# Second stage of a graph and expert network: SiLU in one function, the output bias on VectorE, the first and last tile outside the loop, the padding beside the last scatter

**Profiler page.** The page is one execution under the profiler, slowest core; times in us unless marked ns, Lnnn a source line. Parts: engine busy times, 40 slices in busy tenths (PEclk is TensorE's granted clock), DMA queues, the critical chain, the costliest instruction groups (busy, mean ns, idle before and its releaser), DMA issues.

```text
span 1803.7 us, 37556 instructions
## 1 busy us (share of the span) xinstructions
PE 1610.8 (89%) x10749; PEld 1197.6 (66%) x10797; DVE 1360.9 (75%) x4269; ACT 1124.8 (62%) x2442; POOL 602.9 (33%) x645
## 2 busy tenths in 40 slices
PE   3789889988988988989999884599999999999997
PEld 2456565566656656656666553488888888888886
DVE  2588999899899899888988867366666666666665
ACT  1566666666666657667766543366666666666665
POOL 1223353354244344323312323133333333333333
PEclk9889889889988988989998886799999999999999
DMA  5211221231232122111200321343333333333333
GB/s 155 70 53 39 86 89 54 71 106 37 78 100 75 48 92 89 47 60 60 72 5 33 111 87 48 97 61 60 59 59 59 59 59 59 59 59 59 59 59 59
DMA packets 91937, 121.40 MB, mean 67 GB/s; under 512 B 9664, under 2 KB 70976, under 8 KB 91846
## 3 DMA queue, kind: packets, MB, share of 16 engines
q1 hardware_dynamic: 56262, 75.09, 13.8%
q0 software_dynamic: 27136, 36.81, 12.2%
q10 hardware_dynamic: 8448, 8.39, 1.4%
HBM read 66.62 MB, written 53.65 MB: 67 GB/s over the span
## 4 chain that ended last, share of the span: by engine, by line
PE 78%; DVE 14%; ACT 2%; issue 2%; DMA 2%; SPq 1%; POOL 1%; POOLq 0%; ACTq 0%; DVEq 0%
PE bank L861 20%; PE bank L773 12%; PE bank L879 11%; PE bank L793 10%; PE bank L808 4%; PE bank L763 3%; PE bank L755 3%; PE bank L708 3%; DVE top L1037 2%; PE bank L790 2%; DVE top L1053 2%; PE bank L837 2%; DVE xn L1041 2%; PE bank L876 2%; PE bank L816 2%
## 5 line engine op out<-in xcount | busy, mean ns | idle before, releaser
L861 PE MATMUL bank<-xt,f1h 128*128 128x256 f16 x2304 | 382.5, 273 | 1.6 <-DVE xt L1222 1.6
L551 POOL DMA_INDIRECT out<-whx,tsel x144 | 224.5, 1559 | 446.1 <-ACT whx L670 343.6
L861 PE MATMUL bank<-xt,late 128*128 128x256 f16 x1152 | 314.6, 273 | 0.0
L1235 DVE SCALAR_TENSOR_TENSOR S<-S 128x256 f32<-128x256 f32 x288 | 122.5, 425 | 169.5 <-ACT S L654 164.8
L861 PEld LDWEIGHTS bank<-xt,f1h 128*128 x2304 | 225.8, 98 | 28.5 <-issue 2.0
L879 PE MATMUL bank<-f2h,xn 128*128 x1152 | 213.7, 274 | 0.0
L653 ACT ACTIVATE S<-bank,bsel 128x256 f32<-128x256 f32 x288 | 136.6, 474 | 87.2 <-PE bank L861 80.9
L773 PE MATMUL bank<-whx,S 128*128 128x256 f32 x704 | 182.8, 406 | 1.2 <-ACT S L617 0.6
L879 PE MATMUL bank<-late,xn 128*128 x576 | 157.0, 273 | 0.0
L773 PEld LDWEIGHTS bank<-whx,S 128*128 128x128 f32 x704 | 138.4, 206 | 22.9 <-issue 4.0
L1237 DVE SCALAR_TENSOR_TENSOR S<-bank,bsel,S 128x256 f32<-128x256 f32 x288 | 139.4, 484 | 10.2
(11 more groups left out here) (283 smaller groups left out, 3733.1 us busy)
## 6 DMA issues: line engine op xcount, KB each, us to landing
pay<-rows SPq DMA_DIRECT2D x74, 265.0 KB, 2.8
adj<-in_adj SPq DMA_DIRECT2D x16, 1024.0 KB, 7.7
late<-in_f SPq DMA_DIRECT2D x24, 512.0 KB, 4.1
low_d<-late SPq DMA_DIRECT2D x24, 256.0 KB, 4.4
xin<-in_x SPq DMA_DIRECT2D x11, 512.0 KB, 5.3
out<-xr ACTq DMA_DIRECT2D x11, 512.0 KB, 2.9
late<-low_d SPq DMA_DIRECT2D x8, 512.0 KB, 7.9
late<-in_x SPq DMA_DIRECT2D x5, 512.0 KB, 5.5
```

The lines of the kernel that those rows point to most:

```text
L551: eng.indirect_dma_start(out, bass.IndirectOffsetOnAxis(tsel[:, q, s:s + 1], 0), ys[q][:, s, :], None, compute_op=ALU.add).then_inc(s_add, 16)
L861: ins = eng.matmul(pmm[c][:, half * SLOTS:(half + 1) * SLOTS], w[:, bass.ds(e, 1), k, f:f + P].rearrange("p e f -> p (e f)"), gxh[v][:, s, ...
L1235: eng.scalar_tensor_tensor(th[c], th[c], 1.0, z1[c], ALU.add, ALU.mult).then_inc(s_silu, 1)
```

**Old kernel.**

| | before |
|---|---|
| median of 3 runs | 1808.22 us (1806.38 to 1808.38) |
| profiled execution, its own time | 1805.85 us |
| its span | 1803.7 us |
| PE busy | 1610.8 us, 89% |
| PE weight loads | 1197.6 us, 66% |
| DVE busy | 1360.9 us, 75% |
| ACT busy | 1124.8 us, 62% |
| POOL busy | 602.9 us, 33% |
| mean granted TensorE clock | 0.933 of full speed |

**Task.**

```python
def _L1_ffn_ref(x, router_w, router_b, fc1_w, fc1_b, fc2_w, fc2_b):   # 8 experts, hidden 512
    logits = jnp.einsum('btd,ed->bte', x, router_w) + router_b
    topk_val, topk_idx = jax.lax.top_k(logits, 2)
    weights = jax.nn.softmax(topk_val, axis=-1)
    cw = jnp.einsum('btk,btke->bte', weights, jax.nn.one_hot(topk_idx, 8))
    h = jnp.einsum('btd,efd->btef', x, fc1_w) + fc1_b
    h1, h2 = jnp.split(h, 2, axis=-1)
    a = jax.nn.silu(h1) * h2
    y = jnp.einsum('bteh,edh->bted', a, fc2_w) + fc2_b
    return jnp.einsum('bted,bte->btd', y, cw)

x = x + _L0_gnn_ref(_layernorm(x), adj, ...)   # x is 16 x 512 x 256
x = x + _L0_ffn_ref(_layernorm(x), ...)        # 4 experts, dense
x = x + _L1_gnn_ref(_layernorm(x), adj, ...)
x = x + _L1_ffn_ref(_layernorm(x), ...)        # the second stage of the kernel
```

**Patch.**

- ScalarE computes SiLU of a hidden block in one function, where a tanh, an affine copy and a VectorE multiplication did it before; VectorE then needs one instruction for a block's gated value, and the scale of the high and low parts moves into the split.
- The fc2 bias is no longer the first matmul of each output. It is loaded into all partitions in place of the adjacency tile, scaled once by GpSimd, and VectorE adds it while it takes the output out of PSUM; ScalarE then scales the sum in SBUF.
- The number of tiles goes from 72 to 71. The first tile's hidden values and the last tile's output stand outside the loop, and no empty tile is worked.
- The tile table is made with four wide instructions over 8 x 75 elements in place of three narrow ones for each expert.
- The padding of the eight regions is issued by SyncE and ScalarE, four each, as soon as the counts and the padding rows are ready, and no longer behind the last scatter; GpSimd's two own padding writes no longer wait for the table.

Left out of the diff are declarations, the smaller bias row of the first stage and the bias columns.

```diff
...
@@ -34,8 +34,8 @@
 ROW = D + E1 + 1
-TILES = 2 * TOK // SLOTS + E1
-TABLE = TILES + 3
+TILES = 2 * TOK // SLOTS + E1 - 1
+TABLE = TILES + 4
...
@@ -156,6 +154,7 @@
         adj = sb("adj", [P, T, N], I32)
+        fc2b = adj[:, :, :].rearrange("p t n -> p (t n)").bitcast(F32)
         xin = [slot_sb("xin", u, [T, D]) for u in range(U)]
...
@@ -379,6 +381,15 @@
+        ADD0 = 32
+        def write_padding(eng, experts):
+            eng.wait_ge(s_pad, 1)
+            for e in experts:
+                r = eng.value_load(basei[0:1, e:e + 1], min_val=0, max_val=E1 * REGION)
+                eng.dma_start(rows[bass.ds(r, SLOTS), :].rearrange("(s p) d -> p s d", p=P), pad).then_inc(s_padw, 16)
         block = ctx.enter_context(nc.Block())
...
@@ -443,33 +454,33 @@
                 eng.dma_start(f2l[:, e, :, :].rearrange("p c d -> p (c d)"), low[e, 2]).then_inc(s_low, 16)
+            eng.wait_ge(s_link[(B - 1) % U], LAST[(B - 1) % U])
+            eng.dma_start(fc2b, a["fb2"]).then_inc(s_b2, 16)
+            write_padding(eng, range(0, E1, 2))
             for u in range(U):
                 eng.wait_ge(s_scat[u], LAST[u] * 2 * T * 16)
                 eng.wait_ge(s_store[u], 16 + LAST[u] * 16)
             eng.wait_ge(s_table, 1)
-            for e in range(E1):
-                r = eng.value_load(basei[0:1, e:e + 1], min_val=0, max_val=E1 * REGION)
-                eng.dma_start(rows[bass.ds(r, SLOTS), :].rearrange("(s p) d -> p s d", p=P), pad).then_inc(s_padw, 16)
             eng.wait_ge(s_padw, 16 * E1)
-            eng.wait_ge(s_add, 48)
+            eng.wait_ge(s_add, ADD0)
             for j in range(2):
                 r = eng.value_load(tile_row[0:1, j + 1:j + 2], min_val=0, max_val=E1 * REGION)
                 eng.dma_start(gx[j], rows[bass.ds(r, SLOTS), :].rearrange("(s p) d -> p s d", p=P)).then_inc(s_gx[j], 16)
             with eng.Fori(0, TILES // 2) as i:
                 for v in range(2):
-                    hold(eng, s_sel, at(i, 2, v + 2))
+                    hold(eng, s_sel, at(i, 2, v + 1))
                     hold(eng, s_gtr, at(i, 2, v + 1))
                     r = eng.value_load(tile_row[0:1, bass.ds(i * 2 + v + 3, 1)], min_val=0, max_val=E1 * REGION)
                     eng.dma_start(gx[v], rows[bass.ds(r, SLOTS), :].rearrange("(s p) d -> p s d", p=P)).then_inc(s_gx[v], 16)
             for v in range(2):
                 eng.wait_ge(s_gx[v], 16 * (TILES // 2 + 1))
-            eng.wait_ge(s_add, 48 + TILES * 2 * 16)
+            eng.wait_ge(s_add, ADD0 + TILES * 2 * 16)
         @block.gpsimd
         def _(eng):
-            for s, n in ([(s, XR_FIRST) for s in s_xr] + [(s, USED_FIRST) for s in s_used] + [(s_wsp, 1), (s_av, HC), (s_sel, 1)]
+            for s, n in ([(s, XR_FIRST) for s in s_xr] + [(s, USED_FIRST) for s in s_used] + [(s_wsp, 1), (s_yb, 2)]
                          + [(s, 16) for s in s_store]):
...
@@ -537,19 +548,24 @@
-            eng.wait_ge(s_table, 1)
+            eng.wait_ge(s_b2, 16)
+            eng.tensor_scalar(fc2b, fc2b, SZ, 0.0, ALU.mult, ALU.add).then_inc(s_b2s, 1)
+            eng.wait_ge(s_pad, 1)
             eng.dma_start(out[TOK:TOK + SLOTS, :].rearrange("(s p) d -> p s d", p=P), pad[:, :, 0:D]).then_inc(s_add, 16)
             eng.dma_start(rows[E1 * REGION:, :].rearrange("(s p) d -> p s d", p=P), pad).then_inc(s_add, 16)
-            eng.dma_start(brow2, parts_d[:, NB0:NB]).then_inc(s_add, 16)
+            def scatter(i, c, q):
+                hold(eng, s_ys, at(i, 2, c + 1))
+                hold(eng, s_add, at(i, 64, ADD0 + 32 * c))
+                for s in range(2):
+                    eng.indirect_dma_start(out, bass.IndirectOffsetOnAxis(tsel[:, q, s:s + 1], 0),
+                                           ys[q][:, s, :], None, compute_op=ALU.add).then_inc(s_add, 16)
             with eng.Fori(0, TILES // 2) as i:
-                for v in range(2):
-                    hold(eng, s_ys, at(i, 2, v + 1))
-                    hold(eng, s_add, at(i, 64, 48 + 32 * v))
-                    q = 1 - v
-                    for s in range(2):
-                        eng.indirect_dma_start(out, bass.IndirectOffsetOnAxis(tsel[:, q, s:s + 1], 0),
-                                               ys[q][:, s, :], None, compute_op=ALU.add).then_inc(s_add, 16)
+                for q in range(2):
+                    scatter(i, q, q)
+            scatter(TILES // 2, 0, 0)
...
@@ -641,34 +657,45 @@
+            write_padding(eng, range(1, E1, 2))
             eng.wait_ge(s_gtr, 1)
-            eng.activation(gxh[0][:, 0, :, :], ptr[0][:, :].rearrange("p (k n) -> p k n", k=KC), ACT.Copy, scale=SX).then_inc(s_gxh, 1)
+            def rows_hi(v):
+                eng.activation(gxh[v][:, 0, :, :], ptr[v][:, :].rearrange("p (k n) -> p k n", k=KC), ACT.Copy, scale=SX).then_inc(s_gxh, 1)
+            def gated_hi(v, c):
+                eng.activation(ah[v][:, c, :], av[c], ACT.Copy, scale=SX / SZ).then_inc(s_ah, 1)
+            def tile(i, n, v):
+                eng.wait_ge(s_bsel, at(i, 2, n + 1))
+                for c in range(HC):
+                    eng.wait_ge(s_h, at(i, 2 * HC, n * HC + c + 1))
+                    eng.activation(th[c], pmm[c][:, 0:SLOTS], ACT.Silu, scale=1.0 / SZ, bias=bsel[:, v, c:c + 1]).then_inc(s_th, 1)
+                    if c >= 1:
+                        eng.wait_ge(s_av, at(i, 2 * HC, n * HC + c))
+                        gated_hi(v, c - 1)
+                eng.wait_ge(s_gtr, at(i, 2, n + 2))
+                rows_hi(1 - v)
+                eng.wait_ge(s_av, at(i, 2 * HC, n * HC + HC))
+                gated_hi(v, HC - 1)
+            def scale_out(i, n, q):
+                eng.wait_ge(s_yb, at(i, 2, n + 3))
+                eng.wait_ge(s_sel, at(i, 2, n + 1))
+                for s in range(2):
+                    ins = eng.activation(ys[q][:, s, :], ys[q][:, s, :], ACT.Copy, scale=gsel[:, q, s:s + 1])
+                ins.then_inc(s_ys, 1)
+            rows_hi(0)
+            tile(0, 0, 0)
             with eng.Fori(0, TILES // 2) as i:
-                for v in range(2):
-                    q = 1 - v
-                    eng.wait_ge(s_bsel, at(i, 2, v + 1))
-                    for c in range(HC):
-                        eng.wait_ge(s_h, at(i, 2 * HC, v * HC + c + 1))
-                        eng.activation(th[c], pmm[c][:, 0:SLOTS], ACT.Tanh, scale=0.5 / SZ, bias=bsel[:, v, c:c + 1]).then_inc(s_th, 1)
-                        eng.activation(z1[c], pmm[c][:, 0:SLOTS], ACT.Identity, scale=0.5 / SZ * SX / SZ,
-                                       bias=bsel[:, v, HC + c:HC + c + 1]).then_inc(s_th, 1)
-                        if c >= 1:
-                            eng.wait_ge(s_av, at(i, 2 * HC, HC + v * HC + c))
-                            eng.activation(ah[v][:, c - 1, :], av[c - 1], ACT.Copy).then_inc(s_ah, 1)
-                    eng.wait_ge(s_gtr, at(i, 2, v + 2))
-                    eng.activation(gxh[q][:, 0, :, :], ptr[q][:, :].rearrange("p (k n) -> p k n", k=KC), ACT.Copy, scale=SX).then_inc(s_gxh, 1)
-                    eng.wait_ge(s_av, at(i, 2 * HC, HC + v * HC + HC))
-                    eng.activation(ah[v][:, HC - 1, :], av[HC - 1], ACT.Copy).then_inc(s_ah, 1)
-                    eng.wait_ge(s_yp, at(i, 2, v + 1))
-                    eng.wait_ge(s_add, at(i, 64, 16 + 32 * v))
-                    eng.wait_ge(s_sel, at(i, 2, v + 1))
-                    for s in range(2):
-                        ins = eng.activation(ys[q][:, s, :], (pf if q else psm)[:, s * D:(s + 1) * D], ACT.Copy, scale=gsel[:, q, s:s + 1])
-                    ins.then_inc(s_ys, 1)
+                for q in range(2):
+                    tile(i, q + 1, 1 - q)
+                    scale_out(i, q, q)
+            scale_out(TILES // 2, 0, 0)
...
@@ -838,48 +865,57 @@
+            def hidden(i, n, v):
+                e = eng.value_load(tile_expert[0:1, bass.ds(i * 2 + n + 1, 1)], min_val=0, max_val=E1 - 1)
+                eng.wait_ge(s_gxl, at(i, 2, n + 1))
+                for c in range(HC):
+                    if n:
+                        eng.wait_ge(s_av, at(i, 2 * HC, (n - 1) * HC + c + 1))
+                    for half in range(2):
+                        m = 0
+                        for k in range(KC):
+                            f = half * HID + c * P
+                            for w, s in ((f1h, 0), (f1h, 1), (f1l, 0)):
+                                ins = eng.matmul(pmm[c][:, half * SLOTS:(half + 1) * SLOTS],
+                                                 w[:, bass.ds(e, 1), k, f:f + P].rearrange("p e f -> p (e f)"),
+                                                 gxh[v][:, s, k, :], start=(m == 0), stop=(m == 5))
+                                m += 1
+                    ins.then_inc(s_h, 1)
+            def expert_out(i, n, q):
+                e = eng.value_load(tile_expert[0:1, bass.ds(i * 2 + n + 1, 1)], min_val=0, max_val=E1 - 1)
+                eng.wait_ge(s_al, at(i, 2 * HC, (n + 1) * HC))
```

(140 more changed lines are left out.)

**After the run.** The edit cost 0.94% of the run time.

| | before | after |
|---|---|---|
| median | 1808.22 us | 1824.09 us (1823.58 to 1825.77) |
| ratio | 1 | 1.0094, 95% interval 1.0075 to 1.0112 |
| profiled span | 1803.7 us | 1821.5 us |
| PE busy | 1610.8 us | 1587.0 us |
| DVE busy | 1360.9 us | 1279.8 us |

The account below looks back on a forecast made before the run. The prediction took TensorE's matmuls to bound the second stage, one tile every 8.93 us. Savings of 46 us less 5 us of costs gave 41 us, hence 1767 us, between 1757 and 1783.

Parts of the forecast that it names:

- this ring: Second stage: scatter, row selection, bias addition and scaling take about 8.1 us against a tile of 8.5; waits 2 us in sum.
- The bias matmuls: Second stage, TensorE: two fc2 bias multiplications of 0.21 us leave each of 72 tiles, saving 30 us.
- The border: Between the stages: with padding issued beside the last scatter, the first row load leaves at about 1134 us, 7 us earlier.
- The missing tile: Second-stage loop: 71 tiles worked instead of 72 plus an empty output, saving another 8.5 us.
- the second tile's wait: Start of the second stage: with no output work in front, this tile waits for its low rows, costing about 2 us.
- The rival built on that: ScalarE, second stage: eight SiLU/copy changes a tile at 1 us each, some 13 us a tile, about 2100 us; slower: 0.04.

**Why the prediction was wrong.**

**Main cause.** The forecast was 1767 us and the kernel took 1824 us. The bias addition was put on VectorE behind the row selection of the following tile, and that selection waits until the scatter two tiles back of it has landed. VectorE works in order, so the addition waits too, then ScalarE's scaling, then the next scatter: a ring one tile long, with a scatter's latency in it, and longer than TensorE's work. The mean tile grew from 8.98 to 9.33 us. The forecast took 0.42 us off it, which gives 8.56, and 70 x 0.77 = 54 us are nearly all of the 57 us that are missing. Before the change, no instruction of VectorE that had waited for the previous scatter stood in the way of the next one. With the addition merely placed ahead of the selection, the kernel took 0.983 of the time before (1774.5 us beside 1805.0). With the bias put back on TensorE and all else kept, it took 0.993 (1792.9 us). With the addition done twice, it took 1859.3 us.

**The step that failed.** The prediction named this ring and gave it "about 8.1 us against a tile of 8.5", so that only "some waits of 2 us in sum" were left. The ring's length is the term that was mis-sized. One lap in the changed kernel took 9.18 us: from the start of the selection to its end 0.28, to the addition's start 0.61, the addition with its hand-over 0.72, the two scalings 0.92, to the scatter's start 0.95, the first scatter instruction 1.55 and the gap behind it 0.30, and from there to the next selection 3.85. Its instructions and the landing are 7.3 us of it, the three gaps 1.86. The prediction doesn't say how its 8.1 is made up. If its 3.8 us to landing contain the second of its "two issues of 1.56 us", as they do in the trace, 0.8 us were left for all gaps; if both issues stand beside the 3.8, the same instructions come to 8.8 us without any gap, and the ring was already longer than the tile. The two large gaps could be read in the trace before: VectorE stood idle 0.59 us ahead of the copy that needs a register loaded, and 0.74 us passed on GpSimd's side ahead of the last scatter, behind ScalarE's scaling.

```profile
1524.65 0.17 DVE L1231 COPY bsel<-fb 128x12 f32 x1 [0.59 <-issue]
```

```profile
1795.60 0.74 issue
1796.35 0.27 POOL out L551
```

With the expert number loaded ahead of the wait instead, the kernel took 0.982 of the time before (1771.4 us): the 0.6 us of that one gap were all that lay between a gain and a loss.

**The row loads** were late as well (TensorE's weight loads waited 41 us for them), but as a consequence: a load leaves once the selection is done. When the addition went ahead of the selection, the loads left later in the tile, and yet TensorE waited 3 us for them in all.

**The bias matmuls.** Their 0.42 us a tile was a fair price: the kernel before without them took 0.981 (1774.1 us beside 1809.0, a tile 0.46 us shorter). In the new loop not all of it comes back even with the ring open: the tile was 8.67 us. There the rows of a tile land only 0.36 us before it is turned, TensorE's sequencer waits for them before it loads the output's expert number, and so that load delays the output by up to 0.56 us. With the load moved ahead of the hidden matmuls, the tile was 8.55 us and the kernel took 0.977 (1766.4 us beside 1809.0). Of the 57 us missing, the ring is thus 46 (70 x 0.66, from 9.33 to 8.67) and this load 8 (70 x 0.12, from 8.67 to 8.55). The prediction had no term for it. The border's missing 2 us are most of the rest.

**The missing tile and the border** were about right. With the bias on TensorE as before, they and the rest made 12 us of gain (1805.0 to 1792.9), where 8.5 us for a tile and 7 us for the border, less some 2 us for the second tile's wait, had been forecast. In the changed kernel the first row load left 5.2 us earlier and not 7: the padding was seen to land at 1135.2 us instead of 1134, and SyncE needed another 0.8 us before the load, for which the forecast had nothing.

**SiLU** as such was no danger: ScalarE loads a table for it once, in the first tile, and not eight times a tile, and the SiLU of a block took 462 ns where the tanh had taken 474. The rival built on that was an empty one; the rival that came true, the ring, had been given 2 us.

**What to carry to other kernels.**

When work moves to an engine with time to spare, look at what stands ahead of it in that engine's order: if that waits for the result of a later step, the work closes a ring, and the engine's busy share says nothing about it. Compare the length of such a ring with the tile by taking it from the trace from one instruction's start to the next one's, with the gaps called "issue" in it, and not by adding up instructions; where the margin is 5%, as 8.1 against 8.5 us, the sum cannot decide. Put a wait for something far away last in the loop body, and register loads ahead of waits, not behind them.

**What the runs showed of the hardware.**

- Between an instruction of VectorE and one behind it that needs a freshly loaded register, 0.61 us passed. The load alone took 0.30 us, its register arithmetic 0.19. The Trainium skill, "DMA: Bandwidth & Descriptors", section "Latency and other measured facts", gives about 600 ns as the floor of a `tensor_load`; the load by itself took half of that here. Moved ahead of the wait for the scatter, it took 0.62 us out of the lap.
- TensorE's register load stayed hidden when it began 0.42 us or more before the four turning matmuls ahead of the output, and did not when it began 0.36 us before them or later: the output then started 0.54 to 1.00 us behind the turn's start instead of 0.44 (64 tiles of the kernel with the addition ahead of the selection).
- From the end of ScalarE's last scaling to the start of GpSimd's scatter instruction 0.95 us passed, 0.74 of them in one gap named "issue", in the laps of the ring around 1510 us.
- ScalarE loaded a table before the first SiLU, in the stretch from 1136 us on, once. This is from the kernel with the addition ahead of the selection:

```profile
1141.71 1.28 ACT L675 ACT_TABLE_LOAD   x1 [3.69 <-PE bank L881]
```

  The Trainium skill, "ScalarE: Activation LUTs", section "What ACT_TABLE_LOAD costs", has 1283 ns for the load itself; the trace agrees.
- The granted clock played no part: over the whole execution it was 0.933 before, 0.930 after, 0.931 with the addition ahead of the selection, and from 1200 to 1750 us 1.00, 0.99 and 1.00.
